# Cross-attention and expert FFN on one core: where the wait for the padding rows stands, and where the expert table is computed

## The edit

The wait for `pads_stored` moves from ahead of `finish_rows` of batch 30 into `store_rows`, right ahead of the indirect store. The table is computed right after the last `place_rows`, ahead of the look at the flag; a copy stands in the flag's block. The wait for the stored rows goes from VectorE (with the `rows_done` signal) to SyncE. The order of operations inside the table is the same.

```diff
-            def store_rows(b, data, par):
+            def store_rows(b, data, par, pads=0):
...
                 for s in (z_done, r_id, r_row, r_slot):
                     pool.wait_ge(s, b + 1)
+                if pads:
+                    pool.wait_ge(pads_stored, pads * E * 16)
                 nc.gpsimd.indirect_dma_start(y_dram, ...).then_inc(row_stored[par], 16)
...
                 add_rows(b, par, before)
-                store_rows(b, b, par)
+                store_rows(b, b, par, 1)
...
-            pool.wait_ge(pads_stored, E * 16)
             for b in range(B - 2, B):
                 finish_rows(b, b % 2, b // 2)
...
             sp.wait_ge(t_ready, 2)
-            sp.wait_ge(rows_done, 1)
+            for k in range(2):
+                sp.wait_ge(row_stored[k], (B // 2 + 1) * 16)
             for j in range(TB):
                 tile(j, j, None)
...
             place_rows(B - 1, 1, rlink, job(B, "R2", "after"))
 
+            def expert_table(turn):
+                link = Chain(dve, t_chain, turn, 11)
+                link(nc.vector.scalar_tensor_tensor(out=t_int[:, :], in0=run[0:1, :], ...))
...
+                nc.vector.tensor_scalar(table[:, 0, :], t_exp[:, :], float(E - 1), None, ALU.min).then_inc(t_ready, 1)
+
+            for name in ("first", "prefix", "tile_row"):
+                dve.wait_ge(loaded[name], 16)
+            expert_table(0)
+
             dve.wait_ge(flag_ready, 1)
             unbounded = dve.value_load(flag[0:1, 0:1], min_val=0, max_val=1)
             with dve.If(unbounded):
...
+                expert_table(1)
-
-            for name in ("first", "prefix", "tile_row"):
-                dve.wait_ge(loaded[name], 16)
-            link = Chain(dve, t_chain, 0, 11)
...
-            for k in range(2):
-                dve.wait_ge(row_stored[k], (B // 2 + 1) * 16)
-            nc.vector.memset(credit[0:1, 11:12], 0.0).then_inc(rows_done, 1)
```

More of the change, by code:

```diff
@@ L259, in build @@
             "g_s_ps g_bias g_exp g_pt_ps g_pt_done g_o_ps g_o_done g_ot_ps g_ot_done g_chain")
-        t_chain, t_ready, pad_ready, pads_stored, rows_done = sems("t_chain t_ready pad_ready pads_stored rows_done")
+        t_chain, t_ready, pad_ready, pads_stored = sems("t_chain t_ready pad_ready pads_stored")
         y_loaded, w_loaded = (sems(" ".join(f"{n}{k}" for k in range(TB))) for n in ("y_loaded", "w_loaded"))
@@ L501, in _ @@
                 sp.wait_ge(pads_stored, 2 * E * 16)
+                sp.wait_ge(t_ready, 4)
+                for k in range(2):
+                    sp.wait_ge(row_stored[k], (B + 1) * 16)
             def tile(k, j, reused):
@@ L553, in _ @@
                                              scale=SCALE, accum_out=ssum[:, h:h + 1]).then_inc(g_exp, 1)
+                act.wait_ge(t_ready, 4)
             def hidden(k, j, half):
@@ L867, in _ @@
             place_rows(B - 1, 1, rlink, job(B, "R2", "after"))
+            def expert_table(turn):
+                link = Chain(dve, t_chain, turn, 11)
+                link(nc.vector.scalar_tensor_tensor(out=t_int[:, :], in0=run[0:1, :], scalar=float(P - 1), in1=first_s[0:1, :],
+                                                    op0=ALU.add, op1=ALU.subtract))
+                link(nc.vector.tensor_scalar(t_int[:, :], t_int[:, :], P.bit_length() - 1, None, ALU.logical_shift_right))
+                link(nc.vector.tensor_copy(t_num[:, :], t_int[:, :]))
+                link(nc.vector.tensor_tensor(t_pre[:, :, :], prefix_s[:, :, :],
+                                             t_num[:, :].unsqueeze(1).to_broadcast([1, E, E]), ALU.mult))
+                link(nc.vector.tensor_reduce(t_cum[:, :], t_pre[:, :, :], AX.X, ALU.add))
+                link(nc.vector.tensor_tensor(t_ge[:, :, :], tile_row_s[:, :].unsqueeze(2).to_broadcast([1, TILES, E]),
+                                             t_cum[:, :].unsqueeze(1).to_broadcast([1, TILES, E]), ALU.is_ge))
+                link(nc.vector.tensor_scalar(t_skip[:, :], t_num[:, :], -float(P), float(REGION), ALU.mult, ALU.add))
+                link(nc.vector.tensor_reduce(t_exp[:, :], t_ge[:, :, :], AX.X, ALU.add))
+                link(nc.vector.tensor_tensor(t_ge[:, :, :], t_ge[:, :, :],
+                                             t_skip[:, :].unsqueeze(1).to_broadcast([1, TILES, E]), ALU.mult))
+                link(nc.vector.tensor_reduce(t_row[:, :], t_ge[:, :, :], AX.X, ALU.add))
+                link(nc.vector.scalar_tensor_tensor(out=t_row[:, :], in0=tile_row_s[:, :], scalar=float(P), in1=t_row[:, :],
+                                                    op0=ALU.mult, op1=ALU.add))
+                nc.vector.tensor_scalar(table[:, 1, :], t_row[:, :], float(E * REGION), None, ALU.min).then_inc(t_ready, 1)
+                nc.vector.tensor_scalar(table[:, 0, :], t_exp[:, :], float(E - 1), None, ALU.min).then_inc(t_ready, 1)
+            for name in ("first", "prefix", "tile_row"):
+                dve.wait_ge(loaded[name], 16)
+            expert_table(0)
             dve.wait_ge(flag_ready, 1)
@@ L871, in _ @@
             with dve.If(unbounded):
-                dve.wait_ge(loaded["first"], 16)
                 for k in range(2):
@@ L942, in _ @@
                 nc.vector.tensor_copy(t_pad[:, :], run[0:1, :]).then_inc(pad_ready, 1)
-                for k in range(2):
-                    dve.wait_ge(row_stored[k], (B + 1) * 16)
-            for name in ("first", "prefix", "tile_row"):
-                dve.wait_ge(loaded[name], 16)
-            link = Chain(dve, t_chain, 0, 11)
[L950 to L971, removed]
-                dve.wait_ge(row_stored[k], (B // 2 + 1) * 16)
-            nc.vector.memset(credit[0:1, 11:12], 0.0).then_inc(rows_done, 1)
+                expert_table(1)
             def affine(k, j, half):
@@ L1253, in _ @@
                         ranks(again, job(b, "R2", "again"))
+                pe.wait_ge(t_ready, 4)
             def turn(k, j, half):
```

## The program it belongs to

```python
# 32 batches, x (32,100,128), ctx (32,1444,128), 16 heads of 8
x = x + xattn(layernorm(x), ctx)          # softmax(q k^T / sqrt(8)) v, then wo and bias
y = layernorm(x)
assign = argmax(y @ centroids.T, axis=-1) # one of E = 8 experts for every row
h = relu((layernorm(y) * ln_g[e] + ln_b[e]) @ W1[e] + b1[e])   # 128 -> 512
x = x + y + h @ W2[e] + b2[e]             # 512 -> 128, e = assign of the row
```

## Baseline

| | before |
|---|---|
| time, median of 3 | 979.33 us (977.67 to 981.0) |
| profiled execution: time / span | 974.46 us / 972.5 us |
| granted TensorE clock, mean | 0.955 |
| busy PE / ACT / DVE / POOL | 858.0 / 609.6 / 514.2 / 293.0 us |
| chain that ended last, by engine | PE 66%, DVE 14%, issue 8%, SPq 4%, DMA 4%, POOL 2% |

### Its profile

One profiled execution on the slowest core, in us unless ns is written; L12 is line 12 of the kernel. 1 busy time (PEld: TensorE's weight loads), 2 busy tenths in 40 slices (PEclk: granted clock), 3 DMA queues, 4 the chain that ended last, 5 costly groups with the idle time before them and its releaser, 6 DMA issues.

```text
span 972.5 us, 38836 instructions
## 1 busy us (share of the span) xinstructions
PE 858.0 (88%) x14337; PEld 565.5 (58%) x14338; DVE 514.2 (53%) x1669; ACT 609.6 (63%) x642; POOL 293.0 (30%) x522
## 2 busy tenths in 40 slices
PE   4498999999999999999999999999999999736893
PEld 2255666566656666666656665666666666426783
DVE  6044555565665565555655555555565555142231
ACT  0465766766767776776677667767767677703451
POOL 3022333333223223223323332223233332022654
PEclk7699999999999999999999999999999999956997
DMA  5557666665655555556666666655556665706761
GB/s 131 129 126 208 139 137 137 136 131 136 131 130 130 130 131 131 127 131 139 137 137 137 137 139 139 134 129 132 128 130 132 137 138 118 183 11 172 194 194 34
DMA packets 145326, 130.78 MB, mean 134 GB/s; under 512 B 66754, under 2 KB 131341, under 8 KB 145164
## 3 DMA queue, kind: packets, MB, share of 16 engines
q1 hardware_dynamic: 140428, 122.08, 55.3%
q0 software_dynamic: 3136, 5.08, 1.9%
q10 hardware_dynamic: 1728, 3.18, 1.1%
HBM read 41.24 MB, written 8.68 MB: 51 GB/s over the span
## 4 chain that ended last, share of the span: by engine, by line
PE 66%; DVE 14%; issue 8%; SPq 4%; DMA 4%; POOL 2%; DVEq 1%; ACT 1%; ACTq 0%; POOLq 0%
PE ps L1123 20%; PE ps L1084 12%; PE ps L1040 11%; PE ps L1021 10%; DVE arena L652 3%; DVE arena L657 3%; PE ps L1283 3%; PE ps L1269 3%; PE ps L1047 2%; DMA x_s<-in_x 1%; SPq L435 1%; SPq L430 1%; PE ps L1032 1%; PE ps L1054 1%; PE ps L1065 1%
## 5 line engine op out<-in xcount | busy, mean ns | idle before, releaser
L534 ACT ACTIVATE arena<-ps 128x1200 f32<-128x1200 f32 x512 | 571.4, 1169 | 241.7 <-PE ps L1084 241.6
L1123 PE MATMUL ps<-arena 128*17 128x200 f32 x6144 | 314.8, 338 | 0.0
L1123 PEld LDWEIGHTS ps<-arena 128*17 128x17 f32 x6144 | 155.1, 97 | 129.5 <-issue 63.7
L1084 PE MATMUL ps<-arena 64*128 64x100 bf16 x6144 | 196.1, 206 | 13.9 <-DMA lower_s<-in_lower 9.8
L1084 PEld LDWEIGHTS ps<-arena 64*128 64x128 bf16 x6144 | 156.5, 94 | 63.8 <-issue 32.3
L300 POOL TENSOR_TENSOR arena<-arena 128x512 bf16<-128x512 f32 (+1 forms) x96 | 106.4, 1108 | 226.6 <-DVE arena L660 226.6
L1021 PE MATMUL ps<-arena,wk_s 128*128 128x512 f32 (+1 forms) x192 | 106.4, 639 | 18.5 <-DVE run L760 7.7
L652 DVE CAST arena<-ps 128x512 bf16<-128x512 f32 (+1 forms) x96 | 63.3, 659 | 111.2 <-PE ps L1021 87.5
L1040 PE MATMUL ps<-wv_s,arena 128*128 128x128 f32 (+1 forms) x768 | 116.2, 291 | 0.1
L669 DVE COPY arena<-ps 128x512 f32<-128x512 f32 (+1 forms) x96 | 62.1, 647 | 102.0 <-PE ps L1040 102.0
L1040 PEld LDWEIGHTS ps<-wv_s,arena 128*128 128x128 f32 (+1 forms) x768 | 92.0, 187 | 19.4 <-issue 10.3
(11 more groups left out here) (111 smaller groups left out, 615.2 us busy)
## 6 DMA issues: line engine op xcount, KB each, us to landing
arena<-arena SPq DMA_DIRECT2D x192, 192.0 KB, 4.2
arena<-arena SPq DMA_DIRECT2D x192, 169.0 KB
arena<-in_ctxT SPq DMA_DIRECT2D x64, 256.0 KB, 3.2
arena<-arena SPq DMA_DIRECT2D x384, 25.0 KB, 1.9
arena<-in_ctxT SPq DMA_DIRECT2D x32, 210.0 KB, 2.7
arena<-in_pack SPq DMA_DIRECT2D x20, 259.0 KB, 3.1
arena<-y_dram SPq DMA_DIRECT2D x32, 128.5 KB, 2.7
arena<-in_pack ACTq DMA_DIRECT2D x12, 259.0 KB, 3.8
```

The lines of the kernel that those rows point to most:

```text
L534: nc.scalar.activation(probs[u % PSLOTS], ps[:, r:r + UB, 0:4 * N], ACT.Exp, scale=SCALE)\
L1084: return nc.tensor.matmul(ps[:, bank, c * N:(c + 1) * N], ks[t // HT][rows, j, t % HT * P:(t % HT + 1) * P], qs[t // HT][rows, j, :], star ...
L1123: last = nc.tensor.matmul(ps[q:q + VW, O_BANK, c:c + 2 * N], va[:, t, p, :], probs[u % PSLOTS][:, k, i * 2 * N:(i + 1) * 2 * N], start=(t ...
```

## A guess before measuring

The chain of waits through the 40 us between attention's end and the first FFN tile was taken as the bound; 7.55 + 1.8 + 3.7 = 13.0 us off, a microsecond or so left for the clock: 967.0 us, 962 to 972.

## Timing with the edit

The edit saved 1.6% of the run time.

| | before | after |
|---|---|---|
| time, median of 4 | 980.16 us (977.67 to 981.15) | 962.94 us (961.66 to 964.32) |
| ratio | 1 | 0.9843, 95% interval 0.9822 to 0.9864 |
| profiled execution: time / span | 974.46 / 972.5 us | 963.04 / 961.1 us |
| granted TensorE clock, mean | 0.955 | 0.962 |

A forecast was written before the change was run, and what follows sets the result against it.

The forecast's parts named there:

- Both mechanisms: Between attention's end and the first FFN tile: moving the padding wait saves 7.55 plus 1.8 us, the table first saves 3.7 us.
- All of the 7.55 us go.: TensorE's idle time before the transpose of batch 30's rows, 845.12 to 852.67, vanishes entirely: 7.55 us.
- At half the clock, 1.8 us more.: Two groups of 24 matmuls behind TensorE's idle stretch run at full clock, 1.21 us instead of 2.10: about 1.8 us more.
- It waits a microsecond at most and nothing reads it soon: The scatter of batch 30's rows, its slots ready at about 850, waits at most a microsecond for the padding; no early reader.
- I take 3.7 us off: Table ahead of VectorE's 3.88 us look at the flag, done at about 873.4 like the last scatter: 3.7 us off.
- A microsecond for the clock coming back later.: In the FFN, which shifts as a whole, the clock returns later relative to its start: a microsecond or so lost.
- The rival, code laid out anew that makes each attention round 0.6 us slower: Each of 31 attention rounds costs 0.6 us more in fetching, 18.6 us in all, ending at 985 us; chance of slower 0.02.

## Afterwards

### Why the prediction was right, and where it was off

The prediction was 967.0 us from a base of 979.33, a gain of 12.3 us. Measured were 962.94 us beside 980.16, and in a second comparison 964.46 beside 977.26: gains of 17.2 and 12.8 us by the medians, of 15.4 and 12.2 us by the ratios 0.9843 and 0.9875. Cut at the end of the last scores, the first pair of traces gives 14.5 us. Both mechanisms were right. That the total came so close is partly luck: the steps below missed by up to 2 us each, in both directions, and a later arrival at the last scores, which no step had, took 3.1 us back in that pair.

**The main cause** is that TensorE no longer waits behind the padding rows. Its transpose of batch 30's rows needed a reciprocal root that GpSimd held back for a DMA that only the row store needs, and the last attention matmuls stood behind it in program order. With only that wait moved to the indirect store of the rows, the kernel took 965.68 us beside 975.63 (ratio 0.9895), and its trace was 10.95 us shorter behind the last scores, about three quarters of the 14.5. The rest is the table, which no longer stands behind VectorE's look at the flag: with only the table and the wait for the stored rows moved, the kernel took 972.69 us (0.9971).

**"All of the 7.55 us go."** They did: the transpose follows the scores without a gap. But 7.55 is not a constant. The transpose starts 1.7 us after the padding lands, so the idle time is that moment less the time at which TensorE is done with the last scores, and in three traces with the old wait it was 7.55, 6.87 and 5.51 us. The prediction had one trace, and that one had the largest.

**"At half the clock, 1.8 us more."** The step was right and the size too small: 2.02 us from the transpose to the next update of `run`, and 0.43 more in the last tail, where two small steps still ran at the full clock (the projection 0.46 us instead of 0.75, the transpose of the heads' output 0.30 instead of 0.43). The 0.43 isn't there every time: in the five traces with the wait moved the last tail took 10.26, 10.27, 10.55, 10.56 and 11.27 us against 10.69 before, with both, one or none of these steps at the full clock. The same two windows of both traces, first before and then after (845.2 to 852.6 us is the idle stretch of before), show the granted clock in the third column from the end, 0.50 being 1.2 GHz and 1.00 being 2.4 GHz:

```profile
845.20:852.60 7.40, 0.00 (x0) 0.00 (x0) 0.38 (x2) 1.75 (x2) 1.11 (x4) 0.64 0.40 84
852.60:860.00 7.40, 6.09 (x59) 3.11 (x59) 3.22 (x16) 0.00 (x0) 1.44 (x5) 0.67 0.00 0
```

```profile
845.20:852.60 7.40, 6.00 (x116) 3.87 (x117) 2.86 (x13) 4.65 (x5) 0.40 (x2) 1.00 0.94 207
852.60:860.00 7.40, 2.58 (x11) 1.39 (x11) 4.04 (x19) 0.00 (x0) 3.17 (x8) 0.76 0.06 15
```

The clock fell in TensorE's idle stretch, and the work behind the stretch paid for it. The Trainium skill says the same in "TensorE: Matmul & The Clock Gate", in its part on the clock gate: an idle array is throttled, and activity releases it. By that rule an idle stretch costs more than its length, and the trace agrees: 24 matmuls took 2.10 to 2.20 us behind it and 1.21 us without it.

**"It waits a microsecond at most and nothing reads it soon",** of the indirect store of batch 30's rows. This step missed. It counted on a padding that lands at about 850, as in the trace of before, and it landed at about 854 and 856. The slots were ready at 852.41 and 853.11 us, and the store went out 2.0 and 3.2 us later, where this step took 0.9 us before. SyncE issues the padding 10.2 to 11.3 us ahead of the end of the last scores in all eight traces, so where TensorE arrives later the padding comes later too. And GpSimd is in order: the sums of batch 31 stand behind the store. In the first trace of the changed kernel the store waited until 854.40 and nobody felt it; in the repeat it waited until 856.26, and VectorE then waited 0.61 us for the sums. The last tail took 11.27 us instead of 10.26 there. The other 0.4 us is the half clock of the two small steps on TensorE, both of which started before the store went out, so it isn't the price of the wait. In the other four traces with the wait moved VectorE didn't wait for the sums. The new place is much better but not free: 0.6 us in one trace of five.

**"I take 3.7 us off" for the table.** Measured 3.39 us in the trace, and 3.75 with the wait for the padding in its old place. The step took the table and the last store to be done at the same time, and a look that is hidden behind the first load. Both came close: the store landed 0.24 us after the table was done and so set the first load, and VectorE's first work in the FFN waited for the weights. With the table ahead of the look but the wait for the stored rows behind it, the first tile load came 8.61 us after the last update of `run` instead of 5.01; with the table behind and the wait ahead, 8.36 us. So neither half alone brings anything. What costs is the look itself, not what stands behind it: 0.7 to 1.0 us for the load of the flag, and then 2.77 to 2.96 us in which VectorE issues nothing after the branch. The Trainium skill, in "Runtime: NRT & Kernel Launch" under "Instruction fetch mechanics", says that a taken branch to a target outside the fetched window has to wait for a DMA to fetch it. The idle time after the jump over the flag's block fits this rule, and its size hardly depended on the work behind it. The traces also hold the packets that bring instructions. In the 2.77 us of before (870.74 to 873.51) there are two (queue, number, MB, share of the DMA engines):

```profile
q8 instruction: 1, 0.02, 3.0%
q14 instruction: 1, 0.01, 0.9%
```

The one of queue 14 starts 0.9 to 1.2 us after the jump in all five traces that show this idle time. Which engine it was for isn't recorded, and no run changed the length of the jump, so that the fetch is the cause is supported but not shown.

**"A microsecond for the clock coming back later."** Wrong in sign in the first pair of traces: the stretch from the first tile load to the end became 1.02 us shorter. In windows of 1 us from the first tile load on, before and after, the granted clock (third column from the end) leaves 0.50 one window earlier (the row of before starts 13.4 us after the load, that of after 12.4 us):

```profile
891.40:892.40 1.00, 1.00 (x10) 1.00 (x10) 0.32 (x1) 0.32 (x2) 0.86 (x1) 0.91 0.67 230
```

```profile
880.00:881.00 1.00, 1.00 (x9) 1.00 (x9) 0.32 (x1) 0.90 (x4) 0.25 (x1) 0.82 0.70 148
```

This is more than scatter: two traces of the kernel before took 94.52 and 94.31 us for this stretch, two of the changed kernel 93.50 and 93.31. With the wait for the padding moved and either half of the table's change put back it was 92.79 and 92.90 us, with that wait alone moved 93.55, and with the table's change alone 93.92. Why the stretch differs by kernel was not isolated.

**The rival, code laid out anew that makes each attention round 0.6 us slower,** didn't happen: from the input norm of the fifth batch to the end of the last scores all eight traces took 743.25 to 743.47 us, and between 108 and 796 us neither trace of the first pair holds a packet that brings instructions.

**What stays open** is how much of the gain survives the first 100 us. At the input norm of the fifth batch the two traces of the kernel before stand at 101.87 and 103.45 us, the six traces of edited kernels at 103.80 to 106.18 us, and this difference stays to the end. No edited operation runs there, so it is either the layout of the code or chance; six traces against two don't settle it. It takes 3.1 us from the 14.5 in the first pair of traces, while the executions that were timed gave 17.2 and 12.8 us by the medians. The kernel before had executions between 973.65 and 981.15 us, and the interval of the first ratio reaches from 13.3 to 17.4 us, so scatter is enough to explain the distance between 17.2 and 14.5.

### What to carry to other kernels

A wait belongs directly ahead of the one operation that needs it; on an engine with program order everything behind it waits too, and so does every engine that needs one of those results. When sizing such an idle stretch, subtract two moving times, add the work behind it that runs at the lower clock, and ask what stands behind the wait in its new place. Work that other engines wait for goes ahead of a data-dependent branch, all of it or none: one of two conditions left behind the branch gave the whole gain of the table back.

### What the runs showed of the hardware

VectorE's look at a flag and the jump over a block that isn't taken cost 3.77 to 3.97 us in every trace where work that others needed stood behind it (five of them), with the table or with a single 0.06 us memset behind it. The padding follows the attention, loosely: with the old wait GpSimd went on at 850.96, 851.97 and 851.51 us, while the last scores ended at 845.12, 846.82 and 847.72. In all eight traces SyncE issued the first of the eight padding stores 10.2 to 11.3 us ahead of the end of the last scores, and GpSimd could go on 15.0 to 17.5 us after that issue, which is 3.8 to 7.4 us after the scores.
